# A graph layer with routed experts on one core: uneven node blocks, four expert chunks, Gram matmuls among the edge groups

## What was changed

The node blocks become 6, 5, 7, 4 and 3 node tiles. The chunks of the experts become four: blocks 0 and 1 together (11 node tiles), then 7, 4 and 3. The highest numbers of expert tiles per chunk are 29, 21, 15 and 13 (78 in all; before 5 x 17 = 85), and `READY` is 47, 76, 93. The Gram matmuls and the column sums leave the prologue's loop and follow the edge groups 0 to 4, one block behind each; the mixer steps shift to groups 5 to 14. The mixer rows are spread one by one behind groups 15 to 39. Tiles are dealt out over a chunk's groups so that 8 are kept for the next routing. In `TAIL` eight `fetch` steps come first, and up to two `back` and `fetch` steps follow each tile. Normalising is halved between VectorE and ScalarE; the layernorm, top-two and list code goes by block sizes. The rank matmuls and the top-two steps move in the order of a chunk with two blocks.

```diff
-BT = 5
-NB = NT // BT
+BLOCKS = (6, 5, 7, 4, 3)
+NB = len(BLOCKS)
+TILE0 = [sum(BLOCKS[:b]) for b in range(NB + 1)]
+BT = max(BLOCKS)
...
-NCH = NB
-CHUNKS = tuple((b, 1) for b in range(NCH))
-MT = [(2 * TP * BT * nb + EX * (P - 1)) // P for _, nb in CHUNKS]
+CHUNKS = ((0, 2), (2, 1), (3, 1), (4, 1))
+NCH = len(CHUNKS)
+FIRST = [TILE0[b0] for b0, _ in CHUNKS] + [NT]
+COUNTED = [FIRST[c + 1] - FIRST[c] for c in range(NCH)]
+MT = [(2 * TP * n + EX * (P - 1)) // P for n in COUNTED]
...
-READY = tuple(NG * (b0 + nb) // NB + 2 for b0, nb in CHUNKS[:-1])
+READY = tuple(NG * t // NT + 2 for t in FIRST[1:NCH])
...
-        LN_DVE = 3
+        LN_DVE = tuple(n // 2 + n % 2 for n in BLOCKS)
...
         PREFIX = []
+        for b in range(NB):
+            PREFIX += [("group", b), ("gram", b)]
         for n in range(1, MIX_STEPS + 1):
-            PREFIX += [("group", n - 1), ("mix", n)]
+            PREFIX += [("group", NB + n - 1), ("mix", n)]
         mixrows = [("mixrow", t) for t in range(NT)]
         G0 = 16
-        for n in range(MIX_STEPS, G0):
-            PREFIX += [("group", n), mixrows.pop(0), mixrows.pop(0)]
+        for n in range(NB + MIX_STEPS, G0):
+            PREFIX += [("group", n), mixrows.pop(0)]
 
         def routing(c):
-            return ([(("z", c), 1, 1), (("route", c, 0), 1, 1), (("unit", c), 1, 1), (("route", c, 1), 1, 1),
-                     (("route", c, 2), 1, 1), (("table", c), 1, 1)])
+            nb = CHUNKS[c][1]
+            out = [("z", c), ("route", c, 0)]
+            for st in range(nb):
+                out += [("unit", c, st), ("route", c, st + 1)]
+            return [(step, 1, 1) for step in out + [("route", c, nb + 1), ("table", c)]]
...
+        KEEP = 8
         EARLY = [("group", g) for g in range(G0, READY[0])]
...
             left = [("tile", n) for n in range(T0[c], T0[c + 1])]
-            while g:
-                EARLY += [g.pop(0), left.pop(0)]
+            now, turns = len(left) - KEEP, len(g)
+            for n in range(turns):
+                EARLY.append(g.pop(0))
+                for _ in range(now * (n + 1) // turns - now * n // turns):
+                    EARLY.append(left.pop(0))
 
         LATE = list(mixrows)
-        at = 0
-        while mixrows:
-            at += 1
-            if EARLY[at - 1][0] == "group":
-                for _ in range(2 if EARLY[at - 1][1] < READY[0] else 1):
-                    EARLY.insert(at, mixrows.pop(0))
-                    at += 1
+        for g in range(G0, READY[0]):
+            if mixrows:
+                EARLY.insert(EARLY.index(("group", g)) + 1, mixrows.pop(0))
...
-        behind, fetched, added = TAIL.index(("table", NCH - 1)), 0, 0
-        for item in TAIL[behind:]:
-            behind += 1
-            if item[0] == "tile" and item[1] >= T0[chunk_of_node_tile(fetched) + 1] + 1 and fetched < CHUNKS[-1][0] * BT:
-                TAIL.insert(behind, ("fetch", fetched))
-                behind, fetched = behind + 1, fetched + 1
-                if fetched - added > 2:
-                    TAIL.insert(behind, ("back", added))
-                    behind, added = behind + 1, added + 1
+        for t in range(FR):
+            TAIL.insert(t, ("fetch", t))
+        at, fetched, added = TAIL.index(("table", NCH - 1)), FR, 0
+        for item in TAIL[at:]:
+            at += 1
+            for _ in range(2 if item[0] == "tile" else 0):
+                if added < fetched - 2:
+                    TAIL.insert(at, ("back", added))
+                    at, added = at + 1, added + 1
+                    if fetched < FIRST[NCH - 1] and item[1] >= T0[chunk_of_node_tile(fetched) + 1] + 1:
+                        TAIL.insert(at, ("fetch", fetched))
+                        at, fetched = at + 1, fetched + 1
...
                 ins.then_inc(xnT_psum, 1)
-                for t in range(t0, t0 + nt):
+
+            def gram_of(b):
+                if b == 0:
+                    pe.wait_ge(srct_ready, 1)
+                for t in range(TILE0[b], TILE0[b + 1]):
                     for m in range(KC):
                         pe.matmul(bank[2 + m][:, 0:D], xn[:, t, m * P:(m + 1) * P], xn[:, t, :], start=(t == 0), stop=(t == NT - 1))
-            pe.wait_ge(srct_ready, 1)
-            for t in range(NT):
-                ins = pe.matmul(bank[4][0:1, 0:D], ones[0:TP, 0:1], xn[:, t, :], start=(t == 0), stop=(t == NT - 1))
-            ins.then_inc(gram_psum, 1)
-
+                    ins = pe.matmul(bank[4][0:1, 0:D], ones[0:TP, 0:1], xn[:, t, :], start=(t == 0), stop=(t == NT - 1))
+                if b == NB - 1:
+                    ins.then_inc(gram_psum, 1)
...
-                pe.wait_ge(hot_ready, c + 1)
-                for n in range(2 * BT):
-                    ins = pe.matmul(bank[COUNT][:, 64:64 + 2 * MT[c]], lane_hot[:, n, :], tile_val[:, n, :, 0:MT[c]],
-                                    start=(n == 0), stop=(n == 2 * BT - 1))
-                ins.then_inc(list_psum, 1)
+                b0, nb = CHUNKS[c]
+                for b in range(b0, b0 + nb):
+                    pe.wait_ge(hot_ready, b + 1)
+                    for n in range(2 * BLOCKS[b]):
+                        ins = pe.matmul(bank[COUNT][:, LIST0:LIST0 + 2 * MT[c]], lane_hot_all[:, n, :], tile_val_all[:, n, :, 0:MT[c]],
+                                        start=(b == b0 and n == 0), stop=(b == b0 + nb - 1 and n == 2 * BLOCKS[b] - 1))
+                    ins.then_inc(list_psum, 1)
```

More of the change, by code:

```diff
@@ L287, in build, with block_of, rows_of @@
         late_ready = sem("late_ready")
[L288 to L291, removed]
         SPLIT = ((0, 112), (112, TP))
+        def block_of(t):
+            return max(b for b in range(NB) if TILE0[b] <= t)
+        def rows_of(a, b):
+            return a[TILE0[b] * TP:TILE0[b + 1] * TP, :].rearrange("(p j) d -> p j d", j=BLOCKS[b])
@@ L294, in columns, with u_rows_of, u_at @@
+        def u_rows_of(c, b):
+            t = TILE0[b] - FIRST[c]
+            return u_rows[c].rearrange("(p j) d -> p j d", j=COUNTED[c])[:, t:t + BLOCKS[b], :]
+        def u_at(t):
+            b = block_of(t)
+            return U_SLOT[b % 2] + t - TILE0[b]
         def columns(a, t):
-            b, j = divmod(t, BT)
-            return a[:, b * BT * TP + j:(b + 1) * BT * TP:BT]
+            b = block_of(t)
+            return a[:, TILE0[b] * TP + t - TILE0[b]:TILE0[b + 1] * TP:BLOCKS[b]]
@@ L299, in column_pair @@
         def column_pair(a, t0, nt):
[L301 to L306, removed]
+            b = block_of(t0)
+            j = t0 - TILE0[b]
+            return a[:, :, TILE0[b] * TP:TILE0[b + 1] * TP].rearrange("q c (p j) -> q c j p", j=BLOCKS[b])[:, :, j:j + nt, :]
@@ L307, in build @@
+        PAIRS = [(t, min(2, TILE0[b + 1] - t)) for b in range(NB) for t in range(TILE0[b], TILE0[b + 1], 2)]
+        PAIR0 = [sum((n + 1) // 2 for n in BLOCKS[:b]) for b in range(NB + 1)]
+        ZG = [[(t, min(4, FIRST[c + 1] - t)) for t in range(FIRST[c], FIRST[c + 1], 4)] for c in range(NCH)]
         ZC = [sum(len(z) for z in ZG[:c]) for c in range(NCH + 1)]
         CONSTS = 12
-        TPAIRS = [(t, min(2, (b + 1) * BT - t)) for b in range(NB) for t in range(b * BT, (b + 1) * BT, 2)]
-        BP = len(TPAIRS) // NB
@@ L312, in build @@
-        UT, RANK, LOGIT, COUNT = 4, 4, 5, 5
+        UT, RANK, LOGIT, COUNT = 4, 5, 5, 5
+        RANK0, LIST0, COUNT0 = 256, 64, 448
         EPS_STEP = 2
-        MIN_TILES = [-(-2 * nb * BT * TP // P) for _, nb in CHUNKS]
-        LN_DVE = 3
+        MIN_TILES = [-(-2 * n * TP // P) for n in COUNTED]
+        LN_DVE = tuple(n // 2 + n % 2 for n in BLOCKS)
         GA, WA = 3, 3
@@ L375, in chunk_of_node_tile @@
         def chunk_of_node_tile(t):
-            return max(c for c in range(NCH) if CHUNKS[c][0] * BT <= t)
+            return max(c for c in range(NCH) if FIRST[c] <= t)
         def tiles(c):
@@ L701, in _ @@
                     act.wait_ge(var_ready, c + 1)
-                    act.activation(sd[:, 0, c * BT:(c + 1) * BT], veps[:, 0, c * BT:(c + 1) * BT], ACT.Sqrt).then_inc(sd_ready, 1)
+                    act.activation(sd[:, 0, TILE0[c]:TILE0[c + 1]], veps[:, 0, TILE0[c]:TILE0[c + 1]], ACT.Sqrt).then_inc(sd_ready, 1)
                 if c > 0:
                     act.wait_ge(shift_ready, c)
-                    for t in range((c - 1) * BT + LN_DVE, c * BT):
+                    for t in range(TILE0[c - 1] + LN_DVE[c - 1], TILE0[c]):
                         ins = act.activation(xn[:, t, :], xres[:, t, :], ACT.Identity, scale=rs[:, 0, t:t + 1], bias=shift[:, t:t + 1])
@@ L764, in route @@
                 if 1 <= st <= nb:
-                    for n in range((b - 1) * BP, b * BP):
+                    for n in range(PAIR0[b - 1], PAIR0[b]):
                         act.wait_ge(uT_psum, n + 1)
                         wait_from(act, logit_psum, n - 1)
-                        w = TPAIRS[n][1] * TP
+                        w = PAIRS[n][1] * TP
                         for i in range(KC):
```

(83 more changed lines are left out.)

137 lines of the change are left out of this document (77 added, 60 removed).

## The computation

```python
xn = layernorm(x)
agg = segment_sum(edge_weight[:, None] * xn[src], dst)
gnn = relu(((1 + eps) * xn + agg) @ w1 + b1) @ w2 + b2
q, k, v = heads(xn @ Wq.T + bq), heads(xn @ Wk.T + bk), heads(xn @ Wv.T + bv)
mix = merge(q @ (k.T @ v) / N) @ Wfc.T + bfc      # no softmax: k.T @ v follows from the Gram matrix of xn
x = x + gnn + mix
f = layernorm(x) * gamma + beta
top2 of f @ Wr + br, softmax over the two -> w
out = x + sum_e w_e * (gelu(f @ W1[e] + b1[e]) @ W2[e] + b2[e])
```

## Where the time went without the edit

| | before |
|---|---|
| median of 3 runs | 881.45 us (881.09 to 892.71) |
| the profiled execution's own time, its span | 883.44 us, 881.6 us |
| granted TensorE clock, mean | 0.829 of full |
| PE, PEld busy | 711.5 us (81%), 642.5 us (73%) |
| POOL, DVE, ACT busy | 527.9 us (60%), 365.2 us (41%), 186.6 us (21%) |
| chain that ended last | PE 52%, POOL 16%, issue 13%, DMA 8%, DVE 6% |
| L1181 Gram matmuls x100, L1184 column sums x50 | 28.3 us, 10.95 us |
| PE idle before L1365 (token lists), for DVE | 43.7 us in 5 waits, longest 11.6 us |
| PE idle before L1378, for the token gathers | 31.7 us in 17 waits |
| first edge gather issued, xn stored | 44.50 us |
| POOL idle before L619, for PE L1255 | 5.85 us at 70.22 us, 75.2 us in all |

### One profiled run, no edit

The page is one execution under the profiler, slowest core; times in us unless marked ns, Lnnn a source line. Parts: engine busy times, 40 slices in busy tenths (PEclk is TensorE's granted clock), DMA queues, the critical chain, the costliest instruction groups (busy, mean ns, idle before and its releaser), DMA issues.

```text
span 881.6 us, 14988 instructions
## 1 busy us (share of the span) xinstructions
PE 711.5 (81%) x4295; PEld 642.5 (73%) x4296; DVE 365.2 (41%) x1354; ACT 186.6 (21%) x480; POOL 527.9 (60%) x576
## 2 busy tenths in 40 slices
PE   2799998976798986789998679999668998729960
PEld 2567897776787885788878678888668897618950
DVE  5512274355233346333326523344642332444544
ACT  2641000010112143012124011123301123513320
POOL 1066777766777754677764477775557730027764
PEclk9997689875699996589999569999657998859985
DMA  8372383345566534556744456753455651238974
GB/s 223 102 212 78 108 296 105 108 125 167 156 196 201 171 89 124 185 167 214 222 116 119 147 170 179 225 178 93 131 174 156 198 177 43 61 102 274 306 222 129
DMA packets 71817, 142.10 MB, mean 161 GB/s; under 512 B 13957, under 2 KB 33601, under 8 KB 71593
## 3 DMA queue, kind: packets, MB, share of 16 engines
q0 software_dynamic: 26448, 72.26, 28.8%
q1 hardware_dynamic: 32888, 57.53, 20.3%
q10 hardware_dynamic: 12384, 11.15, 3.7%
HBM read 120.14 MB, written 20.74 MB: 160 GB/s over the span
## 4 chain that ended last, share of the span: by engine, by line
PE 52%; POOL 16%; issue 13%; DMA 8%; DVE 6%; ACT 3%; SPq 0%; DVEq 0%; POOLq 0%; ACTq 0%
PE bank L1255 16%; POOL ring L619 14%; PE bank L1404 12%; PE bank L1391 9%; DMA ue<-u_rows,tok_all 5%; PE bank L1289 3%; PE bank L1297 3%; PE bank L1181 2%; POOL ue L650 2%; PE bank L1378 2%; PE bank L1184 1%; PE bank L1324 1%; DMA ring<-xn_rows,srct 1%; PE bank L1304 1%; PE bank L1315 1%
## 5 line engine op out<-in xcount | busy, mean ns | idle before, releaser
L619 POOL DMA_INDIRECT ring<-xn_rows,srct x416 | 395.8, 952 | 232.8 <-issue 126.4
L1255 PEld LDWEIGHTS bank<-onehot,ring 128*128 128x128 f32 x1664 | 254.3, 239 | 10.7 <-DMA ring<-xn_rows,srct 5.1
L1255 PE MATMUL bank<-onehot,ring 128*128 128x64 f32 x1664 | 254.2, 321 | 4.2 <-DMA ring<-xn_rows,srct 4.2
L905 DVE TENSOR_SCALAR onehot<-iotaP,rel,wt 128x64 f32<-128x64 f32 x416 | 105.1, 330 | 193.1 <-PE bank L1255 192.9
L796 ACT ACTIVATE hT<-bank,b1T 128x128 f32<-128x128 f32 x340 | 97.2, 368 | 398.9 <-PE bank L1391 363.0
L1404 PE MATMUL bank<-w2e,hT 128*128 x568 | 146.7, 404 | 18.3 <-issue 13.5
L1391 PE MATMUL bank<-xfTe,shared 128*128 128x128 f32 x1136 | 152.9, 292 | 2.4 <-DVE xfTe L1096 1.8
L1391 PEld LDWEIGHTS bank<-xfTe,shared 128*128 128x128 f32 x1136 | 144.4, 205 | 4.7 <-DVE xfTe L1096 2.9
L1404 PEld LDWEIGHTS bank<-w2e,hT 128*128 128x128 f32 x568 | 108.3, 201 | 39.2 <-issue 25.8
L650 POOL DMA_INDIRECT ue<-u_rows,tok_all x85 | 80.4, 946 | 92.5 <-DVE tok_all L1082 35.8
L1096 DVE TENSOR_SCALAR xfTe<-bank,gammaT,betaT 128x128 f32<-128x128 f32 x170 | 61.8, 404 | 114.0 <-PE bank L1378 114.0
(11 more groups left out here) (175 smaller groups left out, 469.6 us busy)
## 6 DMA issues: line engine op xcount, KB each, us to landing
shared<-in_W SPq DMA_DIRECT2D x71, 512.0 KB, 4.4
y_rows<-ye ACTq DMA_DIRECT2D x85, 128.0 KB
ring<-xn_rows,srct POOLq DMA_INDIRECT x416
w2e<-in_W SPq DMA_DIRECT2D x1, 4096.0 KB, 18.3
xres<-in_x SPq DMA_DIRECT2D x5, 560.0 KB
xn_rows<-shared SPq DMA_DIRECT2D x5, 560.0 KB
u_rows<-shared SPq DMA_DIRECT2D x5, 560.0 KB
out<-xres SPq DMA_DIRECT2D x25, 112.0 KB
```

The costliest lines, as they stand in the source:

```text
L619: pool.indirect_dma_start(out=msg[:, r * G + j, :], out_offset=None, in_=xn_rows, in_offset=bass.IndirectOffsetOnAxis(ap=at(j), axis=0)).t ...
L905: ins = dve.tensor_scalar(onehot[:, k % 2 * G + j, :], iotaP[0:LANES, 0:W], rel_flat[:, bass.ds(g * G + j, 1)], wt[:, bass.ds(g * G + j, 1 ...
L1255: ins = pe.matmul(bank[6 + b][:, c * 256:c * 256 + W], msg[:, r * G + j, c * P:(c + 1) * P], onehot[:, b * G + j, :], start=(j == 0), stop ...
```

## Forecast, written ahead of the run

GpSimd's gathers (5.0 us per edge group) and TensorE (81% busy) share the bound. First tile near 360 us, about 365 us until groups end near 727, then about 133 us: 860 us, 2.4% faster, range 838 to 890.

## On the chip

Slower: a run takes 5.7% more time than it did.

| | before | after |
|---|---|---|
| median | 881.27 us (878.75 to 892.71, 4 runs) | 929.56 us (925.49 to 937.96, 4 runs) |
| ratio after / before | | 1.057 (95% interval 1.0472 to 1.0669) |
| profiled execution, its span | 883.44 us, 881.6 us | 925.49 us, 923.7 us |
| PE busy, PE idle | 711.5 us, 170.1 us | 725.4 us, 198.3 us |
| POOL busy | 527.9 us | 519.4 us |

The kernel became slower by 5.7%, although it works through five fewer expert tiles. The rows of the page that answer to the earlier trace rows: busy us, mean ns of one, idle before and its releaser.

The account below looks back on a forecast made before the run.

Parts of the forecast that it names:

- The strongest way to the other side: Late first tile leaves more TensorE work than it can pack at 85% density: 900 us; chance of slower 0.09.
- About 65 used tiles instead of 71, 26 us less: Expert tiles: four chunks instead of five round up less padding, so six tiles less, 26 us saved.
- One chain of routing less: Routing: one chain goes; TensorE waited 43.7 us in five waits for token lists, 9 us each.
- The first GNN matmul cannot start before about 280 us: First chunk: 47 groups at 5 us, first gather near 42 us, so about 280 us against 166.4 before.
- the gathers would lose a stall of 6 us: Start of the kernel: with the Gram moved out of the prologue, gathers lose a stall of 6 us.
- The 39 us of Gram must be paid among the groups: Gram and column sums: 39 us of matmuls leave the prologue and must be paid among the edge groups.
- the 54 us forecast: Start of the edge groups: near 54 us instead of 67.4.
- 80 us from the first GNN matmul to the first tile, near 360 us: After two routed blocks and 11 groups, the first expert tile comes near 360 us instead of 230.
- From there about 365 us until the last edge group: From 360 us, 46 groups, some 48 tiles and routing of two blocks need 365 us with waits.
- The 321 ns that it gives for a matmul of a group: Edge groups on TensorE: 16 matmuls for a group, 321 ns each on average.
- 133 us behind the last edge group: End of the kernel: 159 us before; three used tiles fewer, smaller last block and fewer adds leave about 133.
- the sum's 367: Stretch in the forecast from the first tile near 360 us to the groups' end near 727 us.

## Afterwards

### Why the prediction was wrong

It said 860 us (838 to 890), faster; measured were 929.56 us, slower by 5.7%, outside the range. The strongest way to the other side was named with 900 us, and for another reason.

**The main cause of the measured outcome** is that the change leaves TensorE short of work ahead of the dense stage and behind it, mostly behind GpSimd's gathers, through three of its parts, each worth 1.4 to 1.9 points. With all three (the joined first chunk, the Gram sums among the groups, the new closing order) undone the kernel took 888.8 us instead of 929.6 (ratio 1.0095 instead of 1.057): they carry 4.75 of the 5.7 points.

The largest as measured, though the intervals do not rank the three, is the **joined first chunk**. With the other two parts undone, it alone takes the kernel from 888.8 to 906.9 us (ratio 1.0095 to 1.0287); undone alone, it took the changed kernel to 916.6 us (1.043). Until the first chunk is ready the kernel runs at the pace of GpSimd, which issues one gather in 1.25 us, 5.0 us for an edge group of which TensorE needs 1.9 to 3.7 us. Joining two blocks puts 21 more groups into that stage (+105.6 us) and makes the first routing one of 11 node tiles with no expert tile to fill its waits (+34.4 us); the part after it gets only 127.1 us shorter, with the four saved tiles in that. **The two others** are the Gram sums among the groups (921.1 us with them alone moved back) and the closing order (919.6 us with it alone eased). Undoing both and keeping the four chunks gave 906.9 us, a ratio of 1.0287 instead of 1.057: 2.8 points. The last point is not settled between the dealing out of the tiles, the early fetches, what is left of the new closing order and the rewritten routing code.

Point by point:

- *About 65 used tiles instead of 71, 26 us less.* The count was right (66), and tiles cost what they did. One tile was saved by the uneven blocks (70 with five chunks of them) and four by joining. Joining saved them in the dense stage, but cost more ahead of it than it gave back there. Behind the last token list 15 tiles became 10 (392 to 262 matmuls, 26 a tile) because the last block is smaller; that stretch still did not shrink (96.9 to 100.5 us), since there GpSimd and not TensorE set the pace. With the closing order eased and the Gram sums back in the prologue it took 85.9 us.
- *One chain of routing less.* This arrived: TensorE's waits for the token lists fell from 43.7 to 30.7 us.
- *The first GNN matmul cannot start before about 280 us.* It started at 299.2 us. The floor, 47 groups of 5.0 us behind the first gather, was right; missing were the stalls of the gathers. The claim that the gathers would lose a stall of 6 us is a step that failed: the Gram matmuls hold up the freeing of ring slots, and GpSimd stood still for about 17 us, in waits of 5.01, 8.18, 3.44 and 1.83 us. With the Gram back in the prologue the groups began 18.7 us later and the first GNN matmul came 8.3 us sooner.
- *The 39 us of Gram must be paid among the groups.* They were paid (44.5 us there), and through the stalls also by the gathers, which limit this stage. The edge groups did start earlier for it, at 47.9 us, even before the 54 us forecast, but that bought nothing.
- *80 us from the first GNN matmul to the first tile, near 360 us.* It took 104 us (299.2 to 403.4). The first routing was mis-sized; it alone lasted 83.4 us. The kernel before needed 64 us from its first GNN matmul to its first tile (166.4 to 230.1) for one block of five node tiles; here two blocks with 11 go through the steps in sequence, with nothing but groups between them. The granted clock of that stretch was 0.68, and its later groups took 3.65 us instead of 1.9 to 2.0 us; but it was low there before too (0.74, the same 3.65 us), and what it adds was not measured apart.
- *From there about 365 us until the last edge group.* It was 362 us (403.4 to 765.5). The size was right, though the prediction does not work it out: 46 groups at 2.4 us of busy time and 48 tiles at 4.2 us, from the rows before, are 314 us, and the rest stood for routing and waits. The 321 ns that it gives for a matmul of a group overlap, 1664 of them in 254 us, so 16 times 321 ns is not a group's cost.
- *133 us behind the last edge group.* It was 158 us, as before the change (159). This step took the new closing order as harmless. GpSimd works its list in order: it sat 28.3 us on a fetch that needed a later result, TensorE waited 17.3 us for its tokens, and then four row gathers stood between any two token gathers. With one `back` and `fetch` per tile, behind the token gathers, that wait was 5.2 us and the kernel 919.6 us. The closing order is not the whole error: behind the last edge group there were then still 155 us, and 147.5 us with the Gram also back in the prologue. No kernel that was run came to 133 us, so the saving of 26 us put down to the smaller last block and the fewer adds was too large as well.
- *The way to the other side*, 900 us because TensorE could not pack the work behind the late first tile at a density of 85%, did not happen: it was busy 87% of the stage between the first and the last list, against 83% before. The time was lost ahead of that stage and behind it.

The two terms that failed are thus the start of the first tile and the stretch behind the last edge group. Summed: the first tile 43 us late, the dense stage 5 us shorter than the sum's 367, the end 25 us longer, together the 64 us between 860 us and the span of 923.7 us.

### What to carry to other kernels

Where an engine in front sets the pace of the first stage, every unit of its work that the second kind of work must wait for is paid at its price; a bigger first batch that saves padding has to earn back that and its own routing, which nothing fills. Matmuls that look like filler for a gather-bound stage slow it down as soon as they delay the freeing of ring slots: they belong in small portions behind each group, or where no gather waits (small portions were not tried here). On an engine that works its list in order, a step that waits for a later result must stand behind everything that the critical engine needs, and its rate per step is to be summed against the consumer's: here 5 gathers x 1.25 us against 3.73 us.

### What the runs showed of the hardware

- GpSimd's issue of indirect gathers kept a pitch of 1.25 us in every kernel wherever it waited for nothing, 0.95 us busy and 0.30 us between: 32 in each 40 us from 160 to 280 us of the changed kernel, 32 or 33 in the 40 us from 110 us on in the other seven. A row of 0.95 us is the issue alone; the data landed 2.6 to 5.3 us after the issue for the row gathers, median 3.1 us. The Trainium skill says the same in "Perfetto Trace Analysis", Summary: the profiler window per engine type: for DMAs made by GpSimd's software the window shows descriptor generation and hides the movement; the trace agrees.
- TensorE looked busy for 73% of the time from 280 to 299.2 us, with a granted clock of 0.50, the 1.2 GHz level. A group's 16 matmuls took 3.68 us there and 1.9 to 2.0 us at 2.4 GHz:

```profile
264.25 2.00 PE L1292 MATMUL bank<-onehot,ring 128*128 128x64 f32 x16 [2.03 <-DMA ring<-xn_rows,srct]
269.25 3.68 PE L1292 MATMUL bank<-onehot,ring 128*128 128x64 f32 x16 [3.00 <-DMA ring<-xn_rows,srct]
...
289.20 3.68 PE L1292 MATMUL bank<-onehot,ring 128*128 128x64 f32 x16 [1.30 <-DMA ring<-xn_rows,srct]
```

  So the high busy share of a gather-bound stretch is no sign that TensorE limits it: each of the last groups still waited 1.3 us for its gather. "TensorE: Matmul & The Clock Gate", What's actually happening, in the Trainium skill names these two levels and ties the lower one to idle stretches. The durations agree with the two levels; here the lower one came with TensorE waiting for gathers between the groups: 2.03 us before the last fast group, 3.00 us before the first slow one and 1.3 us before each that followed.
